# Expert tiles of the first 13 token groups interleaved with the last two feed-forwards

### What does this kernel compute?

```python
    def _L0_ffn_ref(x, router_w, w1, w2):
        ...
        logits = tokens @ router_w.T
        topk_vals, topk_idx = jax.lax.top_k(logits, TOP_K)
        weights = jax.nn.softmax(topk_vals, axis=-1)
        h = jnp.einsum('td,edf->etf', tokens, w1)
        h = jax.nn.gelu(h, approximate=False)
        out_all = jnp.einsum('etf,efd->etd', h, w2)
        ...
        output = jnp.sum(weights[:, :, None] * gathered, axis=1)
    x = x + _L0_xcond_ref(_layernorm(x, axis=-1), cond_1024[:, None, :], ctx_1024, ...)
    x = x + _L0_ffn_ref(_layernorm(x, axis=-1), L0_ffn_router_w, L0_ffn_w1, L0_ffn_w2)
```

### Which lines change?

The last three bodies, the plan and the expert phase are rebuilt as one stretch. The tiles are planned in two parts: 59 for groups 0 to 12, and 19 for groups 13 to 15, 78 together. A first plan runs right after the last attention body. Then 82 steps follow, in each of which every engine does its part of a tile, and at fixed steps the pieces of the feed-forwards and routings of groups 14 and 15 and the second plan. The expert buffers lie in memory that attention has left; the tile ring has 12 input and 8 output buffers (8 and 4 before), and the transposes of hidden values, the hidden values and the outputs have one PSUM bank each (two each before). All first-layer pieces of the feed-forwards use one bank (`beside=False`). Seven joints are loaded beside the last tiles, two after them. In the attention bodies, the steps of the routing stand earlier in each engine's order.

```diff
+    LOADED = 8
+    NX, NY, NH = 12, 8, 3
+    FIRST_GROUPS = 13
...
+        self.tiles_of = [n + E - 1 for n in pairs]
+        self.TILES = sum(self.tiles_of)
...
+        self.xps, (self.tps, self.ops, self.hps) = banks[0:2], banks[2:5]
...
 PE, attention bodies
                     key(n, j)
+                    if j == G_JOBS - 3 and r is not None:
+                        ff.transpose_x(pe, r)
                 if finishes(n):
                     transpose_probabilities(n, 0)
+                if r is not None:
+                    ff.router_logits(pe, r)
                 if third(n) is not None:
                     third_tokens(n)
-                if r is not None:
-                    ff.transpose_x(pe, r)
...
-                if r is not None:
-                    ff.router_logits(pe, r)
...
+                scores(n, 0)
                 if r is not None:
                     ff.rank(pe, r)
+                values(n, 0, range(V_JOBS))
...
+                if n > 0 and n + 1 < LAST:
+                    if f is not None:
+                        pe.wait_ge(ff.s_hid, f * ff.FB + 2)
+                    next_tokens(n)
...
 PE, after them
+            f = f_last - 1
+            transpose_probabilities(LAST, 0)
+            ff.transpose_x(pe, f - 1)
+            third_tokens(LAST)
+            weighted_sum(LAST, 0)
+            pe.wait_ge(s_sub, 2 * LAST)
+            moe.turn_plan(pe, 0, Sps)
+            ff.router_logits(pe, f - 1)
+            transpose_probabilities(LAST, 1)
+            weighted_sum(LAST, 1)
+            ff.rank(pe, f - 1)
+            moe.columns = {}
+            for s in range(STEPS):
+                moe.pe_tile(pe, s)
+                if s in (1, 3, 5, 7):
+                    ff.hidden(pe, f, s // 2, beside=False)
+                if s == 4:
+                    third_tokens(LAST + 1)
+                if s == 9:
+                    ff.output(pe, f)
...
+                if s in (20, 22, 24, 26):
+                    ff.hidden(pe, f + 1, (s - 20) // 2, beside=False)
...
+                if s == 40:
+                    moe.turn_plan(pe, 1, mem["tps"])
...
 GpSimd
+            for s in range(STEPS + 1):
+                if 0 <= s - 5 < moe.TILES:
+                    moe.pool_tile(pool, s - 5)
...
+                if s == 19:
+                    ff.fill_rows(pool, f)
+                if 19 <= s < 23:
+                    ff.send(pool, f, (s - 19) // 2, (s - 19) % 2)
...
 VectorE
+            for s in range(STEPS):
+                moe.dve_tile(dve, s)
+                if s in (2, 4, 6, 8):
+                    ff.gated(dve, f, s // 2 - 1, beside=False)
...
+                j = s - (first + moe.NX - 1)
+                if 0 <= j < joints_first:
+                    moe.dve_joint(dve, j)
...
 one step of a tile on TensorE
+    def pe_tile(self, pe, s):
...
+        i = s - 3
+        if 0 <= i < self.TILES:
+            pe.wait_ge(self.s_h, i + 1)
+            if i >= 1:
+                pe.wait_ge(self.s_hT, i)
...
+        if s < self.TILES:
+            pe.wait_ge(self.s_xt[s % self.NX], 16 * (s // self.NX + 1))
...
+        i = s - 1
+        if 0 <= i < self.TILES:
+            pe.wait_ge(self.s_x, i + 1)
+            if i >= 1:
+                pe.wait_ge(self.s_h, i)
...
+        i = s - 4
+        if 0 <= i < self.TILES:
+            pe.wait_ge(self.s_hT, i + 1)
+            if i >= 1:
+                pe.wait_ge(self.s_yt, i)
```

More of the change, by code:

```diff
@@ L39, in __init__ @@
         self.stats, self.mv, self.var, self.rstds = mem["stats"], mem["mv"], mem["var"], mem["rstd"]
-        self.s_ctx = [sem(f"ctx_loaded{u}") for u in range(2)]
+        self.s_ctx = [sem(f"ctx_loaded{u}") for u in range(2)] if context is not None else None
         self.s_stats = sem("stats")
@@ L157, in __init__ @@
         self.x = [sb(f"x{u}", [P, 2, D]) for u in range(2)]
-        self.bank = None
+        moe.nowhere = self.hid[:].rearrange("p c g -> p (c g)")[:, 0:moe.n_rows // P * 2].rearrange("p (n two) -> p n two", two=2).bitcast(U32)
+        self.bank = self.other = None
         SP = 2 * DFF
@@ L281, in send, with bank_of, hidden @@
         nc.gpsimd.tensor_copy(row[:, :, :, D + 1:D + 2], self.share[k % 2][:].unsqueeze(3)).then_inc(self.s_row, 1)
[L282 to L290, removed]
+    def send(self, pool, k, t, c):
+        if t == 0 and c == 0:
+            pool.wait_ge(self.s_row, k + 1)
+        pool.indirect_dma_start(self.moe.rows, bass.IndirectOffsetOnAxis(self.slot[k % 2][:, t, c:c + 1], axis=0),
+                                self.row[k % 2][:, t, c, :], None).then_inc(self.s_sent[k % 2], 16)
+    def bank_of(self, c, beside):
+        return self.other if beside and c == 1 else self.bank
+    def hidden(self, pe, k, c, beside=False):
         FB, GT, h_hi, h_lo = self.FB, self.GT, self.intake.s_hi[0], self.intake.s_lo[0]
@@ L299, in hidden @@
             pe.wait_ge(self.s_counts, k * 2)
-        else:
-            pe.wait_ge(self.s_hid, k * FB + c)
+        elif not (beside and c == 1):
+            pe.wait_ge(self.s_hid, k * FB + (c - 1 if beside and c == 2 else c))
         for i, w in enumerate((FB + c, c)):
-            o, cols = self.bank[:, GT * i:GT * i + GT], slice(P * w, P * w + P)
+            o, cols = self.bank_of(c, beside)[:, GT * i:GT * i + GT], slice(P * w, P * w + P)
             self.nc.tensor.matmul(o, self.w1_hi[:, cols], h_hi[:], start=True, stop=False)
@@ L550, in _ @@
             moe.fill(sp)
-            for n in range(BODIES):
+            for n in range(LAST + 2):
                 if n in (NG + 1, NG + 2):
@@ L559, in _ @@
                     ff.load_x(sp, f + 2)
+            sp.wait_ge(s_S, 2 * LAST)
+            for u in range(2):
+                sp.wait_ge(ff.s_sent[u], ff.sent(moe.FIRST_GROUPS - 1 - (moe.FIRST_GROUPS - 1 - u) % 2))
+            first = moe.first_tile(1)
+            joints_first = sum(b <= moe.FIRST_GROUPS * 2 for _, b in moe.joints())
+            for i in range(moe.TILES):
+                if i == first:
+                    for u in range(2):
+                        sp.wait_ge(ff.s_sent[u], ff.sent(NG - 2 + u))
+                moe.sp_tile(sp, i)
+                j = i - first - moe.NX
+                if i == first + moe.NX - 1:
+                    for t in range(first - moe.NY, first):
+                        sp.wait_ge(moe.s_back[t % moe.NY], moe.returned(t))
+                if 0 <= j < joints_first:
+                    moe.sp_joint(sp, j)
+            for t in range(moe.TILES - moe.NY, moe.TILES):
+                sp.wait_ge(moe.s_back[t % moe.NY], moe.returned(t))
+            for j in range(joints_first, len(moe.joints())):
+                moe.sp_joint(sp, j)
+            sp.wait_ge(moe.s_out, 16 * len(moe.joints()))
         @block.gpsimd
@@ L590, in _ @@
                     ff.ratios(pool, r)
[L591 to L592 removed]
+                normalise(n, 0)
                 if r is not None:
[L594 removed]
+                    ff.fill_rows(pool, r)
+                    for t in range(2):
+                        for c in range(2):
+                            ff.send(pool, r, t, c)
                 if 0 <= n - NG < len(ff.stages):
@@ L631, in _ @@
                         copy_out(("T", n, 0, c), PT[:, 0, QC * c:QC * c + QC, :])
-                if r is not None:
[L633 to L638, removed]
+                for i in range(V_JOBS - 1):
+                    copy_values(n, 0, i)
+                exps(n, 0)
+                copy_values(n, 0, V_JOBS - 1)
                 if f is not None:
@@ L682, in residual @@
                 nc.vector.tensor_tensor(yt, ops[:, 0:D].unsqueeze(1), yt, ALU.add).then_inc(s_y, 1)
-            for n in range(BODIES):
+            for n in range(LAST):
                 z, f, r = third(n), feeds(n), routes(n)
@@ L734, in _ @@
                     ff.gated(dve, f, 3)
+            f = f_last - 1
+            residual(LAST - 2, 1)
+            ff.after_feed_forward(dve, f - 1)
+            dve.wait_ge(s_y, 2 * LAST - 2)
+            intake3.statistics(dve, f)
+            sums(LAST - 1, 1)
+            ff.normalised_x(dve, f - 1)
+            intake3.normalised(dve, f, 0)
+            moe.plan(dve, 0)
+            residual(LAST - 1, 0)
+            ff.route(dve, f - 1)
+            intake3.modulate(dve, f, 0)
+            moe.keep_table(dve, 0, Sps)
+            ff.slots(dve, f - 1)
+            residual(LAST - 1, 1)
+            dve.wait_ge(s_y, 2 * LAST)
+            intake3.statistics(dve, f + 1)
+            first = moe.first_tile(1)
+            joints_first = sum(b <= moe.FIRST_GROUPS * 2 for _, b in moe.joints())
+            for s in range(STEPS):
+                moe.dve_tile(dve, s)
+                if s in (2, 4, 6, 8):
+                    ff.gated(dve, f, s // 2 - 1, beside=False)
+                if s == 3:
+                    intake3.normalised(dve, f + 1, 0)
+                if s == 9:
+                    intake3.modulate(dve, f + 1, 0)
+                if s == 10:
```

(232 more changed lines are left out.)

430 lines of the change are left out of this document (143 added, 287 removed).

### What did one profiled run look like?

One profiled execution on the slowest core, in us unless ns is written; L12 is line 12 of the kernel. 1 busy time (PEld: TensorE's weight loads), 2 busy tenths in 40 slices (PEclk: granted clock), 3 DMA queues, 4 the chain that ended last, 5 costly groups with the idle time before them and its releaser, 6 DMA issues. The chain is left out here.

```text
span 1093.7 us, 19784 instructions
## 1 busy us (share of the span) xinstructions
PE 945.3 (86%) x7215; PEld 752.2 (69%) x7215; DVE 649.6 (59%) x1746; ACT 727.7 (67%) x1314; POOL 431.9 (39%) x574
## 2 busy tenths in 40 slices
PE   5799999999999999998899898888999765199980
PEld 5767777787777777677777776677777554077870
DVE  3855655665565566576776676767766633234434
ACT  3378888887888888767767777677677610056660
POOL 3622232232223245354444444544444332156660
PEclk7799999999999999999999999999999975589995
DMA  8099999900000001000000000000000000123338
GB/s 247 21 217 172 180 145 7 6 1 1 1 1 1 1 11 45 5 19 9 18 20 21 21 21 16 20 11 16 21 15 16 15 10 11 27 70 94 86 84 235
DMA packets 113647, 53.00 MB, mean 48 GB/s; under 512 B 38618, under 2 KB 109872, under 8 KB 113552
## 3 DMA queue, kind: packets, MB, share of 16 engines
q1 hardware_dynamic: 100336, 38.11, 26.3%
q0 software_dynamic: 4752, 9.39, 2.5%
q10 hardware_dynamic: 8464, 4.23, 1.4%
HBM read 22.79 MB, written 28.92 MB: 47 GB/s over the span
## 5 line engine op out<-in xcount | busy, mean ns | idle before, releaser
L621 ACT COPY attn_V<-attn_ring 64x512 f32<-64x512 f32 x512 | 297.3, 581 | 110.5 <-PE attn_ring L788 103.1
L567 POOL TENSOR_TENSOR attn_P<-attn_P,attn_inv 128x1024 f32<-128x1024 f32 x64 | 121.8, 1904 | 271.5 <-DVE attn_inv L674 271.4
L608 ACT COPY attn_G<-attn_ring 128x512 f32<-128x512 f32 x256 | 141.1, 598 | 19.1 <-PE attn_ring L755 8.1
L753 PE MATMUL attn_ring<-s_hi,A_hi 128*128 128x256 f32 x512 | 146.4, 286 | 6.9 <-PEq L893 4.7
L755 PE MATMUL attn_ring<-s_hi,A_lo 128*128 128x256 f32 x512 | 142.9, 279 | 0.0
L754 PE MATMUL attn_ring<-s_lo,A_hi 128*128 128x256 f32 x512 | 142.8, 279 | 0.0
L809 PE MATMUL attn_ops<-attn_V,attn_PT 128*64 128x128 f32 x2048 | 130.2, 282 | 0.0
L768 PE MATMUL two_banks<-attn_G,hT 128*64 128x512 f32 x512 | 126.6, 616 | 0.7 <-ACT attn_G L608 0.7
L809 PEld LDWEIGHTS attn_ops<-attn_V,attn_PT 128*64 128x64 f32 x2048 | 114.5, 140 | 18.3 <-issue 12.9
L662 DVE TENSOR_REDUCE attn_top<-two_banks 128x16 f32<-128x1024 f32 x64 | 78.3, 1223 | 80.6 <-PE two_banks L768 80.6
L753 PEld LDWEIGHTS attn_ring<-s_hi,A_hi 128*128 128x128 f32 x512 | 97.4, 190 | 11.2 <-issue 8.3
(11 more groups left out here) (177 smaller groups left out, 2025.8 us busy)
## 6 DMA issues: line engine op xcount, KB each, us to landing
moe_rows<-moe_blank SPq DMA_DIRECT2D x1, 17160.0 KB, 104.7
ex_xt<-moe_rows SPq DMA_DIRECT2D x72, 65.0 KB, 1.9
ex_joint<-moe_back SPq DMA_DIRECT2D x16, 256.0 KB, 4.1
set_x<-in_x ACTq DMA_DIRECT2D x4, 512.0 KB, 16.3
c_in<-in_ctx SPq DMA_DIRECT2D x16, 128.0 KB, 2.2
ff_x<-in_x SPq DMA_DIRECT2D x16, 128.0 KB, 2.1
out<-y ACTq DMA_DIRECT2D x8, 256.0 KB, 4.1
moe_back<-ex_yt,ex_xt POOLq DMA_INDIRECT x72, 2.2
```

The lines of the kernel that those rows point to most:

```text
L567: nc.gpsimd.tensor_tensor(pr[:], pr[:], inv[p][:].unsqueeze(2).to_broadcast([P, H, S]), ALU.mult).then_inc(s_P, 1)
L608: nc.scalar.copy(out, ring[bank_of[t]][:]).then_inc(s_free, 1)
L621: ins = nc.scalar.copy(V[n % 2][rows, 2 * p + b, QC * c:QC * c + QC, :], ring[bank_of[t]][rows, :])
L753: nc.tensor.matmul(out, A_hi[:, h, :], s_hi_buf[u][:], start=True, stop=False)
```

### How fast was the old version?

| | us |
|---|---|
| median of 3 runs | 1093.38 |
| lowest, highest run | 1092.91, 1097.43 |
| the profiled execution, its time | 1095.45 |
| its span in the trace | 1093.7 |
| busy in the span: TensorE / VectorE / ScalarE / GpSimd | 945.3 / 649.6 / 727.7 / 431.9 |

### What did the forecast say?

It took a serial tail to set the end of the rebuilt part: tiles start at 882 us, then steps 105, feed-forwards 12, queueing 12, joints 12 and a last 12 us, summing to 1035 us, range 1010 to 1060.

### Faster or slower?

Change in run time: -5.0%.

The kernel with the change takes 1039.01 us (median of 4 runs, 1036.96 to 1041.32); the kernel before, run beside it, 1093.14 us. The ratio is 0.9499, with a 95% interval from 0.9466 to 0.9532. The profiled execution took 1038.38 us, its span in the trace is 1036.3 us.

What follows compares the result with a forecast made beforehand.

Steps and rivals of the forecast that it cites:

- The tail before the first tile: Between last attention body and first tile: probabilities, a wait, plan, transpose and load take 20 us, tiles starting near 890, not 954.
- Moved routing saves 8 us in the bodies: In 13 attention bodies: earlier routing cuts the 1.1 us rank wait per body, at most 15 us, counted as 8; start 882.
- 1.28 us a step, 82 steps, 105 us: Tile stretch: TensorE needs 1.28 us per undisturbed tile; 78 tiles in 82 steps take 105 us.
- Feed-forward pieces in the stretch: Tile stretch: the feed-forwards interleaved between the tiles add an estimated 12 us.
- Queueing on single banks: Tile stretch: work queueing behind one another on single banks adds 12 us.
- Joints that hold up the last steps: Last tile steps: seven joints move beside them; VectorE waits for each joint's 4.30 us load between tiles, adding 12 us.
- a tail of 12 us: Kernel end, after the tiles: two joints and a store stay, 12 us.
- The way to the slower side: Tile stretch: single banks and in-order routing waits make steps 2.3 us instead of 1.5, ending at 1103 us; slower given 0.04.

### Why was the prediction right, and where its terms were off?

The forecast was 1035 us (1010 to 1060); 1039.01 us was measured. The main cause is the overlap: two feed-forwards with their routings and the second plan, which leave every engine mostly idle when they run alone, now run between the tiles. With these pieces put back ahead of the tiles and all else kept, the kernel took 1078.45 us, so without the overlap 39.4 of the 54.1 us gained are lost. Alone the pieces filled 52.5 us; beside tiles they lengthen the tile stretch, from the first tile to the last return, by 14.1 us (from 122.6 to 136.7 us). Two other parts of the change count beside it: the deeper ring of tile buffers (25.8 us are lost without it) and the joints beside the last tiles (11.1 us). The three losses sum to 76.3 us, more than the gain, because what is left without all three is slower than the kernel before.

That the sum came so close is luck. The tiles started 7.5 us later than forecast (889.45 instead of 882), the tile stretch took 136.7 us instead of 141 (steps 105, pieces 12, queueing 12, joints 12), and the tail behind it 10.1 us instead of 12: the errors cancel to 1.3 us between the sum of 1035 and the span of 1036.3 us.

The terms of the forecast, in its order:

- *The tail before the first tile, 20 us after the last body.* Right: the last body's output ends at 872.20 (870.15 + 2.05), the first tile starts at 889.45, 17.3 us.
- *Moved routing saves 8 us in the bodies.* Wrong. The step that failed was to take the wait for the rank (the matmul that ranks the tokens of each expert) as time to be won. With the new order in place of the old, TensorE's wait for the rank fell by only 2.5 us between 500 and 850 us, from 11.4 to 8.9 us. With the 4.7 us that it no longer waited for the third intake (the normalised tokens of the feed-forward) that makes 7.2 us, but its wait between two pieces of the first layer grew by 9.3 us. With the old order put back in the bodies the kernel took 1037.12 us, no more than the change.
- *1.28 us a step, 82 steps, 105 us.* The step measured 1.32 us on average over six undisturbed ones, with one bank where there had been two. But the forecast read that step off an undisturbed spot of the trace and took it for the whole stretch, with no term for what kept it undisturbed. That is the tile ring, 12 input and 8 output buffers in place of 8 and 4, which the forecast did not mention: with the ring put back to 8 and 4 the kernel took 1064.83 us, 25.8 us more, and TensorE waited 20.0 us for tile loads in place of 2.8 us. This term held because the change provides what the forecast assumed unsaid.
- *Feed-forward pieces in the stretch, 12 us.* 14.1 us measured.
- *Queueing on single banks, 12 us.* Probably too much. In the change TensorE waits for VectorE and ScalarE 12.3 us in the tile stretch, but much of this stands behind joints. With all joints after the tiles it is 5.5 us (4.0 us for the copy that frees the transposes' bank, 1.5 us for the scaling of outputs). No kernel with two banks each was run in the new stretch, so what single banks cost was not measured by itself.
- *Joints that hold up the last steps, 12 us; a tail of 12 us.* 9.0 and 10.1 us. With all joints after the tiles the kernel took 1050.11 us, so that moving seven of them is worth 11.1 us net.
- *The way to the slower side, steps of 2.3 us.* It did not come: 78 tiles and the pieces took 136.7 us, which is 1.67 us for each of 82 steps.

The gain has a price that the forecast did not see as one. With the overlap, the ring and the joints undone together the kernel took 1110.27 us, 17.9 us more than the kernel before. What is left of the change then is: 78 tiles in place of 72 (9.4 us at the 1.57 us that a tile took before), the order of the bodies, an earlier plan, after which the tiles start 11.9 us sooner (942.2 instead of 954.05), one PSUM bank in place of two for hidden values, their transposes and outputs, and a pipeline that holds a tile one step longer. That the longer pipeline makes a ring of 8 and 4 slower (1.77 us a tile against 1.57 us) fits the chain of waits, which hops from return to load: TensorE waited 17.1 us for loads there, against 7.9 us in the kernel before (its first tile left out), and only 3.0 us for ScalarE and never for VectorE, which speaks against the single banks as the cause. It also fits that the deep ring was worth only 7.1 us in the kernel before. A kernel with the old pipeline depth, or with two banks each, in the new stretch was not run, so this is argued and not shown.

The clock goes with the overlap. With the pieces alone, in bursts with waits between them and TensorE busy 25.4 of 52.5 us, its granted clock was 0.51, the lower level of 1.2 GHz; with tiles between them it was 0.78 up to 905 us and 1.00, the upper level of 2.4 GHz, from there to 1000 us. The Trainium skill, "TensorE: Matmul & The Clock Gate", section "Loop structure matters more than you think", says that whether the matmuls stay warm is decided by the loop nest. The trace agrees: the same pieces ran at 0.51, or for the most part at 1.00, by what stood between them. How much of the 39.4 us is the clock's share was not measured.

### What carries over to other kernels?

A serial chain of small steps at the end of a stage costs its full latency when it stands alone, and much less when it is spread over an independent stream of work: here 52.5 us became 14.1 us. Before such a merge, count how long a buffer is held from load to return; one more pipeline step, or work set between the steps, may ask for a deeper ring (here it was worth 25.8 us, and 7.1 us in the kernel before), and the undisturbed step time of an old trace holds only if the ring covers it. A wait that an earlier issue shortens is no gain until the waits behind it have been added up.

### What did the runs show of the hardware?

GpSimd starts an indirect scatter of 128 rows every 1.26 us when nothing holds it up, 0.96 us of it busy and 0.30 us between two. From 944 to 950 us it ran so without a wait, so the tile step of 1.28 to 1.32 us has two limits at nearly the same place, TensorE and the issue of returns; which one would give way first was not tried.

When joints, stores and tile traffic meet, the DMA engines are nearly full: busy for 0.92 of the time from 1000 to 1016 us, while TensorE was busy for 10.8 of these 16 us. The DMA view of the kernel after, 995 to 1016 us in 40 slices (busy share in tenths, GB/s):

```profile
DMA  7064799988997134999999999971369999889999
GB/s 235 0 166 156 213 328 350 319 251 265 296 355 241 56 47 39 273 341 336 319 344 336 334 346 345 390 257 34 77 172 311 345 344 352 218 247 345 345 345 359
```

The full slices lie mostly between 311 and 359 GB/s. The Trainium skill, "DMA: Bandwidth & Descriptors", section "Specifications", gives about 358 GB/s as the limit of HBM for one core. Most full slices here lie below that figure, but one slice of 390 lies above it, so the trace does not show that this limit holds the transfers. VectorE waits for these loads in the order of its queue, and holds up the tiles: in this stretch TensorE waited once for 3.95 us for a copy that stood behind a joint.

```profile
1008.20 0.69 DVE L1583 TENSOR_TENSOR y<-attn_P,y 128x512 f32<-128x512 f32 x1 [2.27 <-DMA attn_P<-moe_back]
1008.80 0.42 DVE L1570 COPY attn_G<-attn_ring 128x256 f32<-128x256 f32 x1
...
1009.37 0.66 PE L1604 MATMUL attn_ring<-ident,attn_G 128*128 128x128 f32 x2 [3.95 <-DVE attn_G L1570]
```
